# Eight-wide attentions: value products of two key steps sent together, every eighth second-pass product in place of every fourth

## The chip, the cores and the metric

One program runs on the eight cores of one Trainium2 chip. Two cores share one of four batch rows: most sublayers are computed by both in full, the last ones each for its own half of the queries. The metric is the device time of the slowest core, in microseconds (us). Each core has TensorE (PE: products; its weight loads are shown apart as PEld), VectorE (DVE), ScalarE (ACT), GpSimd (POOL) and SyncE (SP, which starts the transfers). An engine works through its own queue in order, and engines wait for one another by semaphores.

## What is computed

Four decoder layers over x of shape 4 x 512 x 128, each of a self-attention, a cross-attention and a feed-forward part, each added to x. Four of the attentions have 16 heads of width 8 and keys of their own; they are what the change touches:

```python
x = x + _L0_attn_ref(_layernorm(x), ...)          # causal, 16 heads of 8
x = x + _L1_attn_ref(_layernorm(x), ...)          # all 512 keys, 16 heads of 8
x = x + _L2_attn_ref(x, ...)                      # causal over a latent, then a window of 32 keys
# in each:
sim  = jnp.einsum('bhid,bhjd->bhij', q, k)        # masked where causal or local
attn = jax.nn.softmax(sim, axis=-1)
out  = jnp.einsum('bhij,bhjd->bhid', attn, v)
```

Two further attentions with heads of 8 (L0_xattn, with squared relu in place of a softmax, and L3_xattn) have only the 77 context keys.

## The kernel before

A softmax here takes two passes. The first pass multiplies queries by keys with queries on the partitions (kind `score`, L1528, plus a mask product L1531 where there is a mask); DVE reduces each row to its maximum (L1742). For each pair of heads PE turns the maxima (`guard`, L1547), and ACT and DVE copy them as an extra row into the queries (L1792, L1750). The second pass multiplies keys by queries with keys on the partitions, maximum subtracted by that row (kind `expo`, L1580, plus mask L1583), and ACT writes the exponentials (L1828) into one of 16 buffers. Four of these lie in tile `p` and twelve in tile `v`, so traces show the same operation under both names. The value product of four heads at one key step (kind `value`, L1619, `value_quad`) uses four strips of 32 columns of the array at a time, four products of two float32 passes each, which the trace shows as eight instructions. It accumulates into one PSUM bank for eight heads; when all key steps of eight heads are in, ACT copies the bank out (`lift`, L1804). A late projection of keys or queries for the next four heads (`spread`; L1121, L1122, L1130, copies L1184 and L1252) is inserted where it falls due.

Queries come 512 at a time. A second-pass step is a tile of 128 keys: four steps for L0_attn, L1_attn and L2_attn_g (in the causal ones with 512, 384, 256 and 128 queries), two steps of two tiles for L2_attn_l, one step (the context) for L0_xattn and L3_xattn.

`plan_quads` (L795) writes out one list of steps, and PE, ACT and DVE each walk through that same list in order (`attend_tensor`, `attend_scalar`, `attend_vector`), skipping what is not theirs. It goes by slots. A slot holds the second-pass products of one step for two heads of a group of four, and of an earlier step for the other two heads: the second pair runs half the steps behind (`skew`, 2 of 4 steps, 1 of 2, 0 of 1). When the second pair has passed a step, the value product of the four heads for it goes into the list `waiting`, with the lift behind it where it is the last. After the second product of the next slot, all that waits is written out. First-pass products are spread between the second-pass ones ahead of their use and run out some slots before the end.

Waits that order this: the second-pass product n waits until the exponentials of n - 2 are done, as there are two PSUM banks for it (L1575 to L1583 stand behind that wait); a first-pass product n waits until DVE has reduced n - 2; a value product waits for its four heads' exponentials; and exponentials n wait, on ACT, until the value product that reads buffer n - 16 is through (`probs_free`, L1000; `THIN_P` is 16).

Of the kernel before, what the change touches and what calls it, by code (L numbers as in the profile page):

```python
# [679 lines left out]
class Attention:  # L680
# [114 lines left out]
    def plan_quads(self):  # L795

        tiles, pairs = self.step_tiles, len(self.units)
        skew = len(tiles) // 2
        slots = []
        for at in range(pairs // 2 * len(tiles) + skew):  # L800
            slot = []
            for odd in range(2):
                q, i = divmod(at - odd * skew, len(tiles))
                if 0 <= q < pairs // 2:
                    slot += [(p, tiles[i]) for p in self.units[2 * q + odd]]
            slots.append(slot)

        scores = [] if self.relu else [(p, t) for p in range(self.heads) for t in self.score_steps]
        per_unit = 2 * len(self.score_steps)
        total = self.heads * len(tiles)  # L810
        lead = per_unit * 3 // 2 if skew else per_unit * 3
        late = [(4 * c - 4 if self.relu else (4 * c - (2, 1)[side == "k"]) * per_unit // 2, (kind, side, c))
                for kind, side, c in self.late]

        ev, done, guards, count, waiting = [], 0, 0, 0, []

        def score(upto):
            nonlocal done, guards
            while done < min(upto, len(scores)):
                project(done)  # L820
                ev.append(("score",) + scores[done])
                if count == 0:
                    ev.append(("warm",))
                done += 1
                if done > (guards + 1) * per_unit or done == len(scores):
                    guard()

        def project(at):
            while late and late[0][0] <= at:
                ev.append(late.pop(0)[1])  # L830

        def guard():
            nonlocal guards
            if not self.relu and guards < pairs and (guards + 1) * per_unit <= done:
                ev.append(("guard", guards))
                guards += 1

        score(per_unit)
        if self.value_scale:
            ev.append(("ka", "out"))  # L840
        score(lead)
        for slot in slots:
            for i, (p, t) in enumerate(slot):
                while not self.relu and guards <= self.unit_of[p]:
                    score(done + 1)
                    guard()
                ev.append(("expo", p, t))
                if self.relu:
                    project(count)
                count += 1  # L850
                score(lead + min(per_unit // 2, count // 2) + count * len(scores) // total)
                if i == 1:
                    while waiting:
                        ev.append(waiting.pop(0))
            for q in {p // 4 for p, t in slot if p % 4 == 3}:
                t = [t for p, t in slot if p == 4 * q + 3][0]
                waiting.append(("value", q, t))
                if t == tiles[-1] and q % 2:
                    waiting.append(("lift", q // 2))
        assert not late and guards == (0 if self.relu else pairs) and done == len(scores)  # L860
        ev += waiting
        return ev
# [1766 lines left out]
```

How the kernel before makes its waits and increments, by code:

```python
    def link(ins):  # L589
        ins.then_inc(sem, 1)
        done[0] += 1
        eng.wait_ge(sem, done[0])
# [18 lines left out]
    def vector(self, e, link):  # L611
# [5 lines left out]
        link(last)  # L617
        for i in range(self.tiles):
            last = e.bn_aggr(co.mv[:, i, :], co.stats[:, i, :])
        link(last)
        if self.kind == "rms":
            link(e.tensor_tensor(sm[:, 4, :], mean, mean, ALU.mult))
            link(e.tensor_tensor(sm[:, 5, :], sm[:, 4, :], var, ALU.add))
            e.tensor_scalar(sm[:, 0, :], sm[:, 5, :], RMS_EPS, None, ALU.add).then_inc(s["variance"], 1)
        else:
            e.tensor_scalar(sm[:, 0, :], var, LN_EPS, None, ALU.add).then_inc(s["variance"], 1)
        e.wait_ge(s["deviation"], 1)
        link(e.reciprocal(sm[:, 2, :], sm[:, 1, :]))
        scale = sm[:, 2, :]
        if self.again is not None:
            link(e.tensor_tensor(sm[:, 3, :], var, scale, ALU.mult))
            link(e.tensor_tensor(sm[:, 4, :], sm[:, 3, :], scale, ALU.mult))
            e.tensor_scalar(sm[:, 0, :], sm[:, 4, :], self.again, None, ALU.add).then_inc(s["variance"], 1)
            e.wait_ge(s["deviation"], 2)
            link(e.reciprocal(sm[:, 5, :], sm[:, 1, :]))
            link(e.tensor_tensor(sm[:, 6, :], sm[:, 5, :], scale, ALU.mult))
            if self.keep is not None:
# [362 lines left out]
    def probs_free(self, e, n):  # L1000
        if self.wide and n >= 4:
            e.wait_ge(self.sub.s["valued"], n - 3)
        elif not self.wide and n >= THIN_P:
```

## Time and profile before

| | us |
|---|---|
| runs of the kernel before | 1022.13 and 1031.91, median 1027.02 |
| the profiled execution: time, span | 1023.5, 1021.7 |
| cores of that execution | 1013.0 to 1021.7 |

The page shows one execution on its slowest core, core 6; times in it are counted from the start of the span. A product's row has its start and its length; the ends of products are modelled, so distances between starts are the better measure. In square brackets stands how long the engine was idle before a row, and after the arrow what ended it. Rows with "x2" or "x8" are merged from that many.

### The profile page before, as it was taken

The page shows a single profiled execution, that of the slowest core. Times are in us where ns is not written, and L with a number is a line of the kernel's source. Part 1 is how long each engine was busy: PE and PEld are TensorE (multiplying, and loading weights), DVE is VectorE, ACT ScalarE, POOL GpSimd, SP SyncE. Part 2 cuts the span into 40 slices and gives each one's busy share as a digit, 9 for nine tenths or more (in the row PEclk, how much of TensorE's full clock was granted, in tenths as well). Part 3 has the DMA queues.
Part 4 walks back from the last instruction along what each step waited for, and adds up shares of the span by engine and source line. Part 5 has one row for each costly group of instructions (what it writes and reads, how often), then busy time and mean ns, then how long its engine had stood idle before and what let it go on. Part 6 is the DMA issues. An engine that isn't in the chain of part 4 may idle for free. (4 is left out here: it accounts for less than half of the span.)

```text
span 1021.7 us, 12945 instructions; the slowest of 8 cores (1013.0 to 1021.7 us)
## 1 busy us (share of the span) xinstructions
PE 891.9 (87%) x4468; PEld 545.7 (53%) x4492; DVE 606.0 (59%) x1387; ACT 515.4 (50%) x1043; POOL 39.9 (4%) x53
## 2 busy tenths in 40 slices
PE   2999878989989889989978998798799988899988
PEld 1565435544434445556633554476355555776667
DVE  2664563667727676776437763754767545884434
ACT  1365553346656766654322554344674516774432
POOL 3100000000003000000020000000200000001000
PEclk9899987978999999999997999789999988999579
DMA  4000200200000000000010001000000030003000
GB/s 132 1 1 1 87 20 13 83 1 1 1 1 24 0 1 1 0 1 1 4 63 0 1 1 56 1 1 9 1 0 1 1 119 1 1 2 154 22 1 5
DMA packets 3485, 20.72 MB, mean 20 GB/s; under 512 B 657, under 2 KB 1246, under 8 KB 2654
## 3 DMA queue, kind: packets, MB, share of 16 engines
q1 hardware_dynamic: 3422, 19.90, 5.7%
q8 instruction: 37, 0.61, 0.3%
q14 instruction: 26, 0.21, 0.1%
HBM read 19.77 MB, written 0.13 MB: 19 GB/s over the span
## 5 line engine op out<-in xcount | busy, mean ns | idle before, releaser
L1828 ACT ACTIVATE p<-ps 128x512 f32<-128x512 f32 (+5 forms) x212 | 111.5, 533 | 112.3 <-PE ps L1577 81.2
L1742 DVE TENSOR_REDUCE guard_thin<-ps 128x1 f32<-128x512 f32 (+4 forms) x256 | 119.6, 494 | 59.9 <-PE ps L1531 44.2
L1603 PE MATMUL ps<-p,v 128*128 128x512 f32 (+5 forms) x368 | 147.8, 500 | 0.0
L1580 PE MATMUL ps<-q_heads,k_parts 128*128 128x512 f32 (+4 forms) x288 | 114.7, 423 | 8.6 <-DVE q_heads L1750 3.1
L554 PE MATMUL ps<-idle,identity_b 128*128 128x512 bf16 x313 | 102.0, 442 | 15.3 <-PEq L1911 9.6
L1528 PE MATMUL ps<-k_parts,q_heads 128*128 128x512 f32 (+4 forms) x256 | 106.4, 435 | 5.0 <-DVE guard_thin L1742 4.4
L1828 ACT ACTIVATE v<-ps 128x512 f32<-128x512 f32 (+4 forms) x180 | 82.3, 474 | 54.8 <-PE ps L1583 37.1
L1575 PE MATMUL ps<-q_high,k_both 128*128 128x512 f32 (+4 forms) x184 | 108.2, 588 | 0.9 <-DVE q_low L1756 0.8
L1742 DVE TENSOR_REDUCE guard_wide<-ps 128x1 f32<-128x512 f32 (+1 forms) x128 | 82.0, 655 | 16.0 <-PE ps L1528 8.8
L1580 PEld LDWEIGHTS ps<-q_heads,k_parts 128*128 128x128 f32 x288 | 59.3, 208 | 55.1 <-ACT v L1828 32.1
L1603 PEld LDWEIGHTS ps<-p,v 128*128 128x128 f32 (+1 forms) x368 | 65.5, 193 | 13.2 <-ACT p L1828 3.4
L1771 DVE RECIPROCAL sums<-sums 128x128 f32<-128x128 f32 x64 | 60.7, 948 | 20.1 <-ACT sums L1808 19.5
L1528 PE MATMUL ps<-k_both,q_high 128*128 128x512 f32 (+1 forms) x128 | 65.4, 517 | 7.6 <-DVE guard_wide L1742 3.1
L1528 PEld LDWEIGHTS ps<-k_parts,q_heads 128*128 128x128 f32 x256 | 54.2, 213 | 24.2 <-DVE guard_thin L1742 17.1
L554 PEld LDWEIGHTS ps<-idle,identity_b 128*128 128x128 bf16 x336 | 35.4, 110 | 56.8 <-issue 38.5
L1577 PE MATMUL ps<-q_low,k_high 65*128 65x512 f32 (+4 forms) x184 | 65.4, 356 | 0.0
L1619 PE MATMUL ps<-v 128*32 128x512 f32 (+4 forms) x432 | 52.7, 472 | 2.2 <-DVE v L1763 1.6
L1575 PEld LDWEIGHTS ps<-q_high,k_both 128*128 128x128 f32 x184 | 35.9, 195 | 25.4 <-issue 19.5
L1395 DVE TENSOR_TENSOR k_both<-ps,k_both 64x512 fp32r<-64x512 f32 (+1 forms) x56 | 32.2, 574 | 28.2 <-ACT k_both L1357 27.2
L1577 PEld LDWEIGHTS ps<-q_low,k_high 65*128 65x128 f32 x184 | 35.6, 194 | 22.5 <-issue 22.5
L1315 PE MATMUL ps<-xt,weights_odd 128*128 128x512 f32 x64 | 34.3, 623 | 7.4 <-DVE q_low L1395 6.2
L1252 ACT ACTIVATE q_heads<-ps 32x512 fp32r<-32x512 f32 (+1 forms) x36 | 19.9, 553 | 39.6 <-PE ps L1130 39.3
(347 smaller groups left out, 1516.8 us busy)
## 6 DMA issues: line engine op xcount, KB each, us to landing
gate_up<-in_L_ffn_gate_up SPq DMA_DIRECT2D x1, 2816.0 KB, 14.8
weights_odd<-in_L_ffn SPq DMA_DIRECT2D x1, 2135.0 KB, 9.9
weights_odd<-in_L_attn SPq DMA_DIRECT2D x1, 2113.0 KB, 8.5
weights_odd<-in_L_xattn SPq DMA_DIRECT2D x1, 2050.0 KB, 7.6
weights_odd<-in_L_ffn SPq DMA_DIRECT2D x1, 1540.0 KB, 8.5
weights_odd<-in_L_xattn SPq DMA_DIRECT2D x1, 1359.0 KB, 6.6
weights_even<-in_L_xattn SPq DMA_DIRECT2D x1, 832.5 KB, 4.5
weights_odd<-in_L_attn_g SPq DMA_DIRECT2D x1, 816.5 KB, 4.6
```

Of the source, the lines that this page charges most:

```text
L554: e.matmul(self.ps[:, bank, :], self.identity_b[:, :], self.idle[:, :], start=True, stop=True, skip_group_check=True)
L1315: last = e.matmul(bank[:, 0:src.shape[1]], w("wq" if kind == "q" else "wk")[:, at], src, start=True, stop=True, skip_group_check=True)
L1395: e.tensor_tensor(low, self.pair_source(kind, pair)[rows, 0:n], high, ALU.subtract).then_inc(s["low"], 1)
L1528: last = e.matmul(bank[:, at:at + m], q[r, qc + qt * 128:qc + qt * 128 + 128], k[r, kc:kc + m], start=True, stop=mask is None, skip_group_ ...
L1575: e.matmul(bank, co.k_both[:, kc:kc + 128], co.q_high[:, qc:qc + m], start=True, stop=False, skip_group_check=True)
L1577: last = e.matmul(bank, co.k_high[0:65, kc:kc + 128], co.q_low[0:65, qc:qc + m], start=False, stop=mask is None, skip_group_check=True)
L1580: last = e.matmul(bank, co.k_parts[:, kc:kc + 128], co.q_heads[:, qc:qc + m], start=True, stop=mask is None, skip_group_check=True)
L1603: last = e.matmul(ps[:, VALUE_BANK + g % 2, first:first + m], co.v[0:keys, self.v_cols(pos, t)], self.probs(n)[0:keys, place], start=opens ...
L1619: last = e.matmul(co.ps[STRIP * i:STRIP * i + STRIP, VALUE_BANK + q // 2, first:first + m], co.v[:, self.v_cols(4 * q + i, t)], self.probs ...
L1742: last = e.tensor_reduce(g[:, qt:qt + 1], bank[:, i * LOCAL:i * LOCAL + m], AX.X, ALU.max, negate=True)
L1771: link(e.reciprocal(sums, sums))
L1828: e.activation(self.probs(n)[0:keys, 0:m], bank, ACT.Exp, scale=self.scale).then_inc(s["probs"], 1)
```

## The change

The list `waiting` is written out only when it holds at least two value products, where there is a skew and no relu; otherwise at least one, as before.

```diff
@@ plan_quads @@
                 count += 1
                 score(lead + min(per_unit // 2, count // 2) + count * len(scores) // total)
-                if i == 1:
+                if i == 1 and sum(x[0] == "value" for x in waiting) >= (1 if self.relu or not skew else 2):
                     while waiting:
                         ev.append(waiting.pop(0))
             for q in {p // 4 for p, t in slot if p % 4 == 3}:
```

So the order in two slots of a four-step attention, with E for a second-pass product, S for a first-pass product, V for the value product of four heads, goes from

```
E S E S V E S E S | E S E S V E S E S
```

to

```
E S E S E S E S | E S E S V V E S E S
```

## Rows read from the trace of the kernel before

**Rows 1.** The page's first part: busy us, share of the span and instructions of each engine.

```profile
PE 891.9 (87%) x4468; PEld 545.7 (53%) x4492; DVE 606.0 (59%) x1387; ACT 515.4 (50%) x1043; POOL 39.9 (4%) x53
```

**Rows 2.** Stretches of L0_attn, L1_attn, L2_attn_g, L2_attn_l: busy us by engine, granted clock, DMA.

```profile
54.50:98.00 43.50, 41.19 (x303) 24.94 (x306) 25.01 (x49) 26.90 (x60) 0.00 (x0) 1.00 0.00 1
243.00:298.00 55.00, 51.86 (x253) 21.73 (x251) 32.06 (x49) 36.96 (x67) 0.00 (x0) 1.00 0.00 1
577.00:624.00 47.00, 44.01 (x338) 26.13 (x337) 24.74 (x49) 28.35 (x67) 0.00 (x0) 1.00 0.00 1
671.00:703.00 32.00, 28.85 (x290) 25.04 (x288) 16.21 (x48) 14.67 (x33) 0.00 (x0) 0.89 0.01 2
```

**Rows 3.** Waits, L1_attn: who waited for whom, us in total, times, longest.

```profile
ACT v L1828 <- PE ps L1580: 9.8, 12, 1.2
DVE guard_thin L1742 <- PE ps L1528: 8.4, 10, 1.0
...
PE ps L1580 <- ACT v L1828: 0.9, 2, 0.5
```

**Rows 4.** In order of time, L1_attn: start, length, engine, line, operation, [idle before].

```profile
260.74 0.40 PE L1528 MATMUL ps<-k_parts,q_heads 128*128 128x512 f32 x1
...
261.06 1.07 PE L1619 MATMUL ps<-v 128*32 128x512 f32 x8
...
262.06 0.50 PE L1580 MATMUL ps<-q_heads,k_parts 128*128 128x512 f32 x1
...
262.40 0.40 PE L1528 MATMUL ps<-k_parts,q_heads 128*128 128x512 f32 x1
...
262.63 0.39 PE L1580 MATMUL ps<-q_heads,k_parts 128*128 128x512 f32 x1
...
296.38 2.08 PE L1619 MATMUL ps<-v 128*32 128x512 f32 x16
```

**Rows 5.** In order of time, L1_attn, slots with first-pass products.

```profile
270.03 1.06 PE L1619 MATMUL ps<-v 128*32 128x512 f32 x8
...
273.57 0.62 PE L1619 MATMUL ps<-v 128*32 128x512 f32 x2
...
274.02 0.60 PE L1619 MATMUL ps<-v 128*32 128x512 f32 x2
...
274.70 0.60 ACT L1804 ACTIVATE o<-ps 128x512 f32<-128x512 f32 x1 [0.81 <-PE ps L1619]
...
275.34 1.97 DVE L1742 TENSOR_REDUCE guard_thin<-ps 128x1 f32<-128x512 f32 x3 [0.98 <-PE ps L1528]
...
277.74 1.06 PE L1619 MATMUL ps<-v 128*32 128x512 f32 x8
...
279.50 2.58 DVE L1742 TENSOR_REDUCE guard_thin<-ps 128x1 f32<-128x512 f32 x4 [0.71 <-PE ps L1528]
```

**Rows 6.** In order of time, L1_attn, slots without first-pass products.

```profile
288.53 0.62 PE L1619 MATMUL ps<-v 128*32 128x512 f32 x2
...
289.52 0.73 PE L1580 MATMUL ps<-q_heads,k_parts 128*128 128x512 f32 x2
290.06 2.27 ACT L1828 ACTIVATE v<-ps 128x512 f32<-128x512 f32 x4 [0.82 <-PE ps L1580]
...
290.71 0.99 PE L1580 MATMUL ps<-q_heads,k_parts 128*128 128x512 f32 x2 [0.45 <-ACT v L1828]
...
294.72 0.62 PE L1619 MATMUL ps<-p,v 128*32 128x512 f32 x2
```

**Rows 7.** In order of time, L2_attn_g (causal): value products of 384 and 128 columns.

```profile
595.40 0.52 PE L1619 MATMUL ps<-p,v 128*32 128x384 f32 x2
...
596.18 0.38 PE L1580 MATMUL ps<-q_heads,k_parts 128*128 128x256 f32 x1
...
602.38 0.30 PE L1619 MATMUL ps<-v 128*32 128x128 f32 x2
...
602.74 0.50 PE L1580 MATMUL ps<-q_heads,k_parts 128*128 128x512 f32 x1
```

## The prediction

> **What bounds the kernel now.** I read the profile page's first part, then four stretches by engine, then the waits inside them, then the instructions in order of time. The page shows PE busy for 87% of the span with DVE at 59% and ACT at 50% [rows 1]. That average does not say who sets the pace where the change acts, so the four stretches come next: the first, second and third run at a granted clock of 1.00 with PE busy for 94% of their time, while the fourth, the local attention, has 0.89 and 90% [rows 2]. From here E is a second-pass product (L1580, with its mask L1583), S a first-pass product (L1528, with L1531), V the value product of four heads at one step (L1619, eight instructions: each float32 product takes two passes), and "exp" ACT's L1828.
>
> PE is busy but not alone. In L1_attn, ACT waited 9.8 us for E and DVE 8.4 us for S, while PE's second-pass products waited only 0.9 us for exps in that tile [rows 3]. Much of the idle time of ACT and DVE follows a V, during which no new E or S arrives. In order of time: one V fills PE for 1.00 us until the next E [rows 4]; two slots with scores last 277.74 - 270.03 = 7.71 us, with DVE idle for 0.98 and 0.71 us behind the V's at 273.57 and 277.74 [rows 5]; two slots without scores last 294.72 - 288.53 = 6.19 us, with ACT idle for 0.82 us behind a V [rows 6].
>
> **What the change does to the order.** A slot of the plan has four E's; V's formed in slot s used to go out after the second E of slot s+1. Now the queue is emptied only when it holds two, so V's leave in pairs after the second E of every other slot. With four key steps (L0_attn, L1_attn, L2_attn_g) 16 V's make pairs in slots 4, 6, ..., 16 and a last pair at the end, which is a pair already before: 7 pairs in place of 14 single V's. The lifts stay where they were. With two double steps (L2_attn_l) 8 V's make 3 new pairs. The two attentions with one step keep a bound of 1, so nothing changes. No instruction, DMA or byte is added or removed; SP's and POOL's queues are not passed.
>
> **The gain on PE.** S to S or S to E inside a run is 0.23 us (262.40 to 262.63). From S to V it is 0.32, V to E 1.00, and E to the next 0.34. The two passes of a V are 0.45 to 0.46 apart (273.57 and 274.02 [rows 5]), so V alone is 0.92. One V by itself thus costs 0.09 + 0.08 + 0.11 = 0.28 us of switching; in a joined pair the second V pays nothing (the pair at the end takes 2.08 us for 16, against 1.06 for 8, and part of the extra waited for an exp) [rows 4]. In a causal attention V to E is 0.78 us at 384 columns and 0.36 at 128, where passes in proportion to the columns take 0.69 and 0.23; with the 0.09 on the way in that is 0.18 to 0.22, so 0.20 us [rows 7]. Bound of the gain: 7 x 0.28 + 14 x 0.20 + 3 x 0.20 = 5.4 us; for the local attention, whose switches I did not take apart, 0.20 is the causal value.
>
> The Trainium skill (TensorEngine Tiling (Array Packing), Tiling Modes, Key Properties) says that a change of tiling mode drains TensorE; the trace agrees that a switch costs something, 0.20 to 0.28 us for going in and out. With the drain of about 128 cycles that the Trainium skill (TensorE: Matmul & The Clock Gate, Part 2: What happens when you issue a matmul) gives, 24 saved pairs of switches would be an estimated 2.6 us; the bound above goes by the rows.
>
> **The new wait.** Second-pass results lie in 16 buffers, and exp n overwrites that of exp n - 16 only when its V is done (L1000). Heads 4q and 4q+1 enter a slot ahead of the other two of their V, by two slots: the V of exps 4k, 4k+1 used to be issued two exps before reuse. In a pair, the first V is issued one slot later, behind E 4k+17, while exp 4k+16 needs it. So at the head of slots 6, 8, ..., 16, six times per four-step attention and 18 times in all, ACT stands at an exp until PE has passed one more E and the first V. That is no deadlock: E 4k+17 needs only exp 4k+15. Behind that exp on ACT stand the next exps and, in slot 8 of L0_attn and L1_attn, a copy of late keys, 128 x 512 like the lift of 0.60 us [rows 5]. In L2_attn_l reuse comes later than the pair; no wait there.
>
> Price of one wait, in L1_attn: last exp to E 0.10 (290.06 + 2.27/4 against 290.71, rounded up), E to V 0.33 (as S to V, 0.32), V to ACT 1.13 (V at 273.57, the lift that waits for it at 274.70; 0.13 more than V to E), together 1.56 us of ACT idle [rows 4 to 6]. From below it is 0, where PE or DVE is late anyway.
>
> - L1_attn, slots without scores (pairs in 14 and 16): 8 exps of 0.57 = 4.54, plus 1.56, plus 0.19 (the E behind the pair comes at 0.92 + 1.00 and is ready 0.54 later; the second exp is done at 1.13 + 1.14) = 6.29 against 6.19: +0.1 each, +0.2. The second V hides behind the two exps; two idles of 0.82 become one of 1.56.
> - L1_attn, slots with scores (five pairs): DVE sets the pace. Eight reductions of 0.66 and the copy of the maxima, counted like one, are 5.94; before, 0.98 + 0.71 idle make 7.63, and 0.08 more is unplaced. Now DVE runs dry 0.79 and 1.05 us behind a V (275.34 - 0.98 against 273.57, 279.50 - 0.71 against 277.74), say 0.9; behind a pair the next S comes at 1.92 + 0.34 and its reduction 0.43 later (275.34 against 273.57 + 1.34), at 2.69: 1.8 idle, once [rows 4, 5]. 5.94 + 1.8 + 0.08 = 7.82: +0.11 each, +0.55. ACT's own chain, 8 x 0.57 + 0.60 for its copy of maxima + 1.56 + 0.19 = 6.9, stays below [rows 5, 6].
> - The late copy in slot 8: the next E but one waits up to 0.60 more; I take 0.5 in L1_attn, 0.3 in L0_attn, where exps are shorter. From below 0.
> - Causal attentions: PE-bound, ACT has slack. The pair 512 + 384 columns (slots 4, 8, 12, 16) leaves 0.78 us behind the first V, and the blocked exp needs about that (0.13 + 0.57 + 0.10): gain kept, -0.20 each, -0.8. The pair 256 + 128 leaves 0.36 us, and an exp of 256, estimated at 0.38 (a little over half of 0.57), needs 0.13 + 0.38 + 0.10: PE waits 0.25, gain gone [rows 7]. L0_attn -0.8 + 0.3 = -0.5; L2_attn_g -0.8.
> - L2_attn_l: 3 x -0.20 = -0.6.
>
> Sum: 0.2 + 0.55 + 0.5 - 0.5 - 0.8 - 0.6 = -0.65 us. Against the profiled execution (span 1021.7, whole 1023.5 us) that is 1022.9; the median of the runs shown is 1027.0, of two that are 9.8 apart, and would give 1026.4. I say 1024.
>
> **Rivals.**
> *The gain lands whole.* If in all four stretches only PE counts, 5.4 us come off: 1018.1. For it: 94% busy PE, 0.9 us of waiting for exps [rows 2, 3]. Against it: slots without scores, where PE plainly waits for exps (0.45 us in each) [rows 6], and a DVE that idles behind every V [rows 5].
> *The buffer wait decides (slower).* Place: the first exp of slots 6 to 16. Each costs up to 1.56 us; all 18 unhidden are 28 us, less 5.4: +22.7, 1046. It decides once ACT's chain over two slots, 6.9 us in L1_attn with scores, passes the 7.7 that DVE and PE need, that is from 0.8 us of further ACT lateness on; without scores it is at that point already. A half-hidden wait gives 28/2 - 5.4 = +8.6: 1032.
> *The clock.* Two V's and a stalled ACT change how PE's bursts and pauses lie. All three four-step stretches have 1.00 now. In the local one, 0.89 over 32 us means 7 us at the lower level, 1.2 GHz in place of 2.4 [rows 2]; such a spell costs at most half its length, 3.5 us. One in each of the three, two thirds of that each: +7, 1030. The Trainium skill (TensorE: Matmul & The Clock Gate, A second HAM failure mode) tells of kernels whose PE idles briefly between groups and loses clock; no row of the three stretches shows it so far.
>
> **How the numbers follow.** Cancelling within -4 and +5 us (1019 to 1028): 0.5. Gain lands: 0.2. Buffer wait decides: 0.25, of which 0.04 beyond 2%. Clock: 0.05. 2%, about what a measurement of this kernel can tell from no change, is 20.5 us: the largest gain of the rows is a quarter of that, so faster has 0.01, slower 0.04, the rest 0.95. The range takes in the whole gain from the lower of the two runs shown (1022.1 - 5.4 = 1017, with some of the spread of the runs below it) and the half-hidden wait at the top: 1015 to 1035.
>
> **What would show it.** V's in groups of 16 in slots 4 to 16, 7 + 7 + 7 + 3 pairs more: the order. No switch between the two: 0.92 us from first V to second. A wait of exp for L1619, 18 times, absent before, of at most 1.6 us: the buffer. Two slots of L1_attn at 7.8 us with scores and 6.3 without; the causal stretches shorter by some 0.5 to 0.8 us. Wrong if the L1_attn stretch grows by over 3 us, if PE waits long for exps in the causal ones, or if a stretch loses its clock of 1.00.

## The result, and the profile after

| | before | after |
|---|---|---|
| median of the runs, us | 1022.95 | 1040.34 |
| ratio, 95% interval | | 1.0158 [1.0131, 1.0186] |
| cores of the profiled execution, us | 1013.0 to 1021.7 | 1032.0 to 1040.9 |

The forecast was 1024, with a range up to 1035: the kernel became slower by 17.4 us, less than 2%, and outside the range. Lengths of attentions below run from the start of an attention's first first-pass product (L1528) to the start of its first L1645, and are read on cores whose die was not slowed in that execution; where an experiment has no ratio, too few of its whole times compare, and its stretches are read instead.

The page's first part for the kernel after answers to [rows 1]: the shares are the same to within one percentage point.

```profile
PE 901.9 (87%) x4492; PEld 551.3 (53%) x4492; DVE 604.7 (58%) x1387; ACT 512.9 (49%) x1043; POOL 39.9 (4%) x53
```

The four attentions as whole stretches, first the kernel before on a core at 1018.9 us (L0_attn, L1_attn, L2_attn_g, L2_attn_l; us, then busy PE, PEld, DVE, ACT, POOL, granted clock):

```profile
33.20:102.70 69.50, 64.85 (x448) 38.89 (x447) 39.78 (x78) 37.89 (x84) 0.00 (x0) 0.99 0.01 1
211.30:297.30 86.00, 80.03 (x338) 35.79 (x336) 53.30 (x87) 48.98 (x88) 0.00 (x0) 0.90 0.00 1
553.20:620.60 67.40, 62.74 (x439) 37.89 (x438) 39.59 (x78) 35.95 (x81) 0.00 (x0) 0.97 0.00 1
651.80:702.70 50.90, 46.09 (x434) 39.06 (x432) 26.73 (x78) 22.25 (x49) 0.00 (x0) 0.89 0.01 1
```

The same view of the kernel after, on a core at 1032.4 us:

```profile
31.90:107.50 75.60, 67.14 (x448) 40.10 (x446) 39.31 (x78) 36.55 (x84) 0.00 (x0) 0.96 0.01 1
215.70:306.40 90.70, 79.87 (x339) 35.61 (x337) 53.05 (x86) 48.34 (x88) 0.00 (x0) 0.91 0.00 1
564.10:636.40 72.30, 64.07 (x439) 38.62 (x437) 39.12 (x78) 34.85 (x81) 0.00 (x0) 0.96 0.00 1
667.70:715.20 47.50, 42.43 (x433) 36.81 (x431) 26.73 (x78) 22.13 (x49) 0.00 (x0) 0.95 0.01 1
```

The three four-step attentions grew by 6.1, 4.7 and 4.9 us, 15.7 us together. PE's busy time in them grew by 3.5 us (64.85 + 80.03 + 62.74 against 67.14 + 79.87 + 64.07), so most of the growth is waiting. Part of it is clock: where no half clock falls between the first exponential and the first L1645, L0_attn takes 59.3 us for that before and 63.7 after, and L1_attn 67.7 and 71.4; in L2_attn_g the 57th exponential, with twelve V's sent in either order, comes 50.6 and 54.6 us behind the first. That is 4.4 + 3.7 + 4.0 = 12.1 us of the 15.7 at equal clock. The local attention is not longer; its 50.9 or 47.8 us before depend on its clock.

Who waited, by the page's costliest groups of the kernel after (busy, mean ns | idle before them, and what ended most of it), and by the view of the value products (their waiters):

```profile
L1580 PE MATMUL ps<-q_heads,k_parts 128*128 128x512 f32 (+4 forms) x288 | 118.5, 435 | 14.9 <-ACT v L1828 4.0
L1828 ACT ACTIVATE v<-ps 128x512 f32<-128x512 f32 (+4 forms) x180 | 80.8, 474 | 86.1 <-PE ps L1619 42.5
L1528 PE MATMUL ps<-k_parts,q_heads 128*128 128x512 f32 (+4 forms) x256 | 107.2, 437 | 10.3 <-DVE guard_thin L1742 9.2
...
  ACT v L1828: 42.5, 18
```

The new wait is there 18 times, as worked out, 42.5 / 18 = 2.36 us each in place of 1.56. PE's second-pass products idle for 14.9 us (8.6 before), its first-pass products for 10.3 (5.0 before).

Two pairs of slots of L1_attn after (the V's of slots 8, 10 and 12), which answer to [rows 5], PE's rows and then ACT's, in order of time:

```profile
274.22 1.06 PE L1619 MATMUL ps<-v 128*32 128x512 f32 x8
275.11 0.60 PE L1619 MATMUL ps<-p,v 128*32 128x512 f32 x2
...
276.08 0.50 PE L1580 MATMUL ps<-q_heads,k_parts 128*128 128x512 f32 x1
...
282.45 1.48 PE L1619 MATMUL ps<-v 128*32 128x512 f32 x10
283.35 0.60 PE L1619 MATMUL ps<-p,v 128*32 128x512 f32 x2
...
290.42 1.06 PE L1619 MATMUL ps<-v 128*32 128x512 f32 x8
```

```profile
275.42 0.60 ACT L1828 ACTIVATE v<-ps 128x512 f32<-128x512 f32 x1 [3.72 <-PE ps L1619]
275.91 0.59 ACT L1252 ACTIVATE k_parts<-ps 128x512 fp32r<-128x512 f32 x1
...
283.65 1.09 ACT L1828 ACTIVATE v<-ps 128x512 f32<-128x512 f32 x2 [1.99 <-PE ps L1619]
```

From the first V to the second it is 0.89 and 0.90 us, with no switch between them. ACT stands until the first V is through, with the late copy behind it at 275.91. Two slots take 8.23 and 7.97 us.

### The profile page after: what moved, and what is told of

Same layout as the page of the kernel before. It is cut to its first block and busy times, and to the rows that moved or that the text cites. A ratio compares the mean times of both kernels' runs of the same rounds, so it can differ in the third digit from the quotient of the medians.

```text
span 1040.9 us, 12969 instructions; the slowest of 8 cores (1032.0 to 1040.9 us)
## 1 busy us (share of the span) xinstructions
PE 901.9 (87%) x4492; PEld 551.3 (53%) x4492; DVE 604.7 (58%) x1387; ACT 512.9 (49%) x1043; POOL 39.9 (4%) x53
## 5 line engine op out<-in xcount | busy, mean ns | idle before, releaser
L1580 PE MATMUL ps<-q_heads,k_parts 128*128 128x512 f32 (+4 forms) x288 | 118.5, 435 | 14.9 <-ACT v L1828 4.0
L1828 ACT ACTIVATE v<-ps 128x512 f32<-128x512 f32 (+4 forms) x180 | 80.8, 474 | 86.1 <-PE ps L1619 42.5
L1528 PE MATMUL ps<-k_parts,q_heads 128*128 128x512 f32 (+4 forms) x256 | 107.2, 437 | 10.3 <-DVE guard_thin L1742 9.2
L554 PE MATMUL ps<-idle,identity_b 128*128 128x512 bf16 x336 | 105.5, 432 | 12.2 <-PEq L1911 8.2
L1580 PEld LDWEIGHTS ps<-q_heads,k_parts 128*128 128x128 f32 x288 | 62.5, 219 | 51.6 <-ACT v L1828 28.5
L1528 PE MATMUL ps<-k_both,q_high 128*128 128x512 f32 (+1 forms) x128 | 66.1, 523 | 7.6 <-DVE guard_wide L1742 3.1
L1528 PEld LDWEIGHTS ps<-k_parts,q_heads 128*128 128x128 f32 x256 | 55.5, 217 | 31.5 <-DVE guard_thin L1742 23.7
L554 PEld LDWEIGHTS ps<-idle,identity_b 128*128 128x128 bf16 x336 | 34.9, 109 | 55.4 <-issue 36.3
L1619 PE MATMUL ps<-v 128*32 128x512 f32 (+4 forms) x432 | 54.9, 524 | 2.2 <-DVE v L1763 1.6
L1688 DVE RECIPROCAL sums<-ps 128x16 f32<-128x16 f32 x18 | 4.6, 255 | 65.0 <-PE ps L1645 64.8
## 6 DMA issues: line engine op xcount, KB each, us to landing
gate_up<-in_L_ffn_gate_up SPq DMA_DIRECT2D x1, 2816.0 KB, 15.7
```

The lines of the kernel that those rows point to most:

```text
L554: e.matmul(self.ps[:, bank, :], self.identity_b[:, :], self.idle[:, :], start=True, stop=True, skip_group_check=True)
L1528: last = e.matmul(bank[:, at:at + m], q[r, qc + qt * 128:qc + qt * 128 + 128], k[r, kc:kc + m], start=True, stop=mask is None, skip_group_ ...
L1580: last = e.matmul(bank, co.k_parts[:, kc:kc + 128], co.q_heads[:, qc:qc + m], start=True, stop=mask is None, skip_group_check=True)
L1619: last = e.matmul(co.ps[STRIP * i:STRIP * i + STRIP, VALUE_BANK + q // 2, first:first + m], co.v[:, self.v_cols(4 * q + i, t)], self.probs ...
L1828: e.activation(self.probs(n)[0:keys, 0:m], bank, ACT.Exp, scale=self.scale).then_inc(s["probs"], 1)
```

## The experiments

The plan's slots are counted from 0; "even" and "odd" are the slots in which a pair of V's is issued. Two theories came first: the 16 buffers (their wait is the whole loss), and the order itself.

**Even pairs without the buffer wait.** Two more buffers take the wait away; the rest is the kernel after.

```diff
-    THIN_V, CTX_V, MORE_P, THIN_P = 16 * 32, 8704, 2176, 16
+    THIN_V, CTX_V, MORE_P, THIN_P = 16 * 32, 8704, 2176, 18
-        at = MORE_P + (n % THIN_P - 4) * N
+        at = MORE_P + (n % THIN_P - 4) * N if n % THIN_P < 16 else 9344 + (n % THIN_P - 16) * N
```

> The pairs as in the change, but with 18 buffers for exponentials in place of 16, so that the first V of a pair is through before its buffer is needed again and ACT's new wait goes. Theory A (the buffer wait costs the time, 18 waits of 0.85 us net): back to the kernel before or below it, ratio 0.994 to 1.002 to before, and no wait of exp for L1619. Theory B (the V's of the odd slots used to lie under DVE's work, and in a pair the second V of an even slot lies open on PE; seen as +0.85 us at the first pair, where no buffer wait exists): most stays, ratio 1.010 to 1.016, exps at the first pair of L2_attn_g still 0.85 us late.

Its stretches, in the columns of above (L0_attn, L1_attn, L2_attn_g):

```profile
34.20:106.20 72.00, 64.96 (x448) 40.06 (x447) 39.34 (x78) 37.54 (x84) 0.00 (x0) 0.98 0.00 1
213.40:302.70 89.30, 80.73 (x338) 37.61 (x336) 53.28 (x86) 48.91 (x88) 0.00 (x0) 0.88 0.00 1
558.60:628.20 69.60, 62.62 (x440) 38.75 (x438) 39.15 (x78) 35.61 (x81) 0.00 (x0) 0.97 0.00 1
```

No exponential waits for a V any more, and still the three are 2.5, 3.3 and 2.2 us longer than before: 8.0 us of the 15.7. The other 7.7 (75.6 - 72.0, 90.7 - 89.3, 72.3 - 69.6) came with the buffer wait. Neither share is free of clock: the 3.3 us of L1_attn hold one spell of 3.4 us at half clock more than before, and the 3.6 us by which L0_attn is longer still in the kernel after go with 3.2 us more of it. At equal clock L0_attn takes 59.3, 61.6 and 63.7 us from its first exponential (before, even pairs with 18 buffers, after), and the 57th exponential of L2_attn_g comes at 50.6, 52.9 and 54.6: 4.6 us of order and 3.8 of wait in the two. So the order alone loses about as much as the wait, which no case of the prediction had.

**A shorter ring under the old order.** Twelve buffers, V's one by one (`THIN_P` 12).

> The kernel before with 12 buffers in place of 16: V's stay single, one per slot, but exp n now waits for the V that is issued behind E n+1, as in the change, at nearly every slot of the three four-step attentions (some 13 each). The wait without the pairs. Theory A: at least as much loss as in the change, ratio 1.016 to 1.035. Theory B: the wait is mostly covered by the exps' slack, ratio 1.000 to 1.008.

1096 to 1103 us but for one execution of 1153, beyond both expectations. A ring shorter by four costs far more than the 18 waits of the change. But L0_attn, 87 to 93 us in place of 69.5, holds 22 to 39 us at half clock, and a spell costs up to half its length, so that half or more of the growth can be clock and not the wait's own price: inconclusive as a measure of one wait.

**Pairs in odd slots,** with 18 and with 16 buffers. The first V goes alone, so all later pairs fall one slot later.

```diff
- ... >= (1 if self.relu or not skew else 2):
+ ... >= (1 if self.relu or not skew or not any(x[0] == "value" for x in ev) else 2):
```

> 18 buffers, and pairs that go out in odd slots (5, 7, ..., 15; the first V goes alone in slot 3), where the guard's products and copies fall, in place of even ones. Theory A: as e1, ratio 0.994 to 1.002. Theory B: V's leave the even slots, where PE is late, and lie in the odd ones, where DVE is: clearly less than e1, ratio 0.993 to 1.006. A third reading (two V's in a row starve DVE wherever they stand): as e1 under B, 1.010 to 1.016.

> Pairs in odd slots with the 16 buffers of the change, so with the buffer wait. Theory A: as the change, ratio 1.013 to 1.019. Theory B: 0.995 to 1.008, a little above e3.

With 18 buffers L0_attn, L1_attn and L2_attn_g take 68.6, 85.4 and 66.1 us: now they are shorter than before, by 0.9, 0.6 and 1.3 us. The same pairs, one slot later, and the sign turns. With 16 buffers (ratio to before 1.0107 [1.0046, 1.0168]) the three are 71.0, 89.7 and 68.0 us, so the wait costs here too, 1.9 us in L2_attn_g. The same kernel with more executions:

> Pairs in odd slots with 18 buffers once more, for an interval. By the stretches of the first look (L0_attn -0.3, L1_attn -0.6, L2_attn_g -1.3, L2_attn_l about -0.4 us) ratio 0.996 to 0.999 to the kernel before. If pairs starve DVE in any slot, 1.003 or more.

Ratio 0.9914 [0.9862, 0.9967], less than 2%, and the lowest of this study. The whole times do not show how much of it the order is: in the same series the kernel with two more buffers alone, whose stretches are those of before, has 0.9959 (below). What the stretches show is 0.9 + 0.6 + 1.3 = 2.8 us, 0.3% of the whole.

**The local attention alone, and 18 buffers alone.** Pairs only where the skew is 1; V's one by one with 18 buffers.

> Pairs only in L2_attn_l, the one attention of the change whose stretch did not grow; the three four-step ones as before. Saved switches alone: -0.4 us, ratio 0.999 to 1.000, and a stretch of L2_attn_l of about 0.4 us less at the same clock. Nothing else may move.

> The kernel before with 18 buffers and single V's: what the buffers do by themselves. No exp waits for L1619 in the kernel before, so ratio 0.998 to 1.002. If it gains more, the buffers and not the order explain e1 and e3.

L2_attn_l takes 50.4 us at a granted clock of 0.89, against 50.9 at 0.89 before: the pairs gain 0.4 to 0.5 us there (0.6 was the forecast). The ratio of the whole is 0.9952 [0.9905, 0.9999], some 5 us, of which this explains a tenth; the rest stays open. Two more buffers without pairs give 0.9959 [0.9905, 1.0014] and the stretches of before (69.4, 85.9, 67.4 us): by themselves they show no gain.

**Is it DVE's reductions?** First theory of the parity: slots set by DVE hide a V. In these three, DVE reduces only 64 of the columns in the three attentions, so that part of the maxima is left out. The single V's have 16 buffers here, the pairs 18.

```diff
-    bank[:, i * LOCAL:i * LOCAL + m], AX.X, ALU.max,
+    bank[:, i * LOCAL:i * LOCAL + (m if self.wide or self.pattern == 'local' else 64)], AX.X, ALU.max,
```

> The kernel before (single V's, 16 buffers) with DVE made light: in L0_attn, L1_attn and L2_attn_g each maximum is taken over 64 columns only, so a part of the computation is left out; PE and ACT do the same work. The base for the next two. Theory B: PE waits less for reductions in the odd slots, so these three stretches get shorter by 1 to 6 us each.

> Even pairs and 18 buffers (as e1) with the light DVE. Theory B (DVE's work in the odd slots used to cover their V's): with the cover gone in both, pairs cost nothing: L2_attn_g and L0_attn 0 to 1.5 us shorter than in e8, against 2.2 and 2.5 longer in e1. Rival (two V's in a row starve ACT, whatever DVE does): still 1.5 to 2.5 us longer than e8.

> Odd pairs and 18 buffers (as e3) with the light DVE. Theory B: no more difference between odd and even slots, stretches of L0_attn and L2_attn_g within 0.7 us of e9. If the slot still matters, by over 1.5 us.

The theory fell. With DVE busy for 23.8 in place of 39.6 us of L2_attn_g, that stretch takes 62.0 us with single V's, 63.8 with even pairs and 61.0 with odd ones; L0_attn 65.2, 66.7 and 64.2. The signs stay, and most of the size; DVE's copies, and ACT's, are still there. These quiet runs also show where a V lies hidden. Here is odd slot 3 of L2_attn_g with single V's, PE's rows, then ACT's and DVE's:

```profile
560.09 0.31 PE L1580 MATMUL ps<-q_heads,k_parts 128*128 128x128 f32 x1
...
560.64 0.62 PE L1619 MATMUL ps<-p,v 128*32 128x512 f32 x2
...
561.64 0.44 PE L1580 MATMUL ps<-q_heads,k_parts 128*128 128x384 f32 x1
...
561.96 0.42 PE L1528 MATMUL ps<-k_parts,q_heads 128*128 128x384 f32 x1
...
562.91 0.48 PE L1580 MATMUL ps<-q_heads,k_parts 128*128 128x512 f32 x1
```

```profile
559.60 1.19 ACT L1252 ACTIVATE q_heads<-ps 32x512 fp32r<-32x512 f32 x2 [0.60 <-PE ps L1130]
560.81 0.59 ACT L1792 ACTIVATE q_heads<-ps 1x512 fp32r<-1x512 f32 x1
561.30 0.25 ACT L1828 ACTIVATE v<-ps 128x128 f32<-128x128 f32 x1
...
559.60 1.38 DVE L1184 CAST q_heads<-ps 32x512 fp32r<-32x512 f32 x2 [0.84 <-PE ps L1130]
561.00 0.23 DVE L1742 TENSOR_REDUCE guard_thin<-ps 128x1 f32<-128x64 f32 x1
561.26 0.68 DVE L1750 CAST q_heads<-ps 1x512 fp32r<-1x512 f32 x1
```

And the same slot with even pairs, where the V has left for slot 4, PE's rows and then DVE's:

```profile
556.06 0.30 PE L1580 MATMUL ps<-q_heads,k_parts 128*128 128x128 f32 x1
...
556.49 0.42 PE L1580 MATMUL ps<-q_heads,k_parts 128*128 128x384 f32 x1
...
557.26 0.44 PE L1528 MATMUL ps<-k_parts,q_heads 128*128 128x384 f32 x1 [0.28 <-DVE guard_thin L1742]
...
558.61 0.47 PE L1580 MATMUL ps<-q_heads,k_parts 128*128 128x512 f32 x1
...
559.88 0.62 PE L1619 MATMUL ps<-p,v 128*32 128x512 f32 x2
...
560.76 0.49 PE L1619 MATMUL ps<-p,v 128*32 128x384 f32 x2
```

```profile
555.57 1.38 DVE L1184 CAST q_heads<-ps 32x512 fp32r<-32x512 f32 x2 [0.84 <-PE ps L1130]
556.98 0.23 DVE L1742 TENSOR_REDUCE guard_thin<-ps 128x1 f32<-128x64 f32 x1
557.24 0.68 DVE L1750 CAST q_heads<-ps 1x512 fp32r<-1x512 f32 x1
557.95 0.36 DVE L1742 TENSOR_REDUCE guard_thin<-ps 128x1 f32<-128x64 f32 x2
```

Count both from the slot's first E (560.09 and 556.06). Without the V the next E comes at 0.43 in place of 1.55 us, 1.12 earlier. Then first-pass products wait for reductions, which stand on DVE behind the copies of late queries and of maxima, 1.38 and 0.68 us long, and by slot 4's first E (128 x 512) it is 2.55 against 2.82: only 0.27 us are left of the 1.12. In slot 4 there are no copies, and the extra V costs 0.88. With whole reductions (the kernel before against even pairs with 18 buffers) less still comes back: slot 4 of L2_attn_g opens with its 13th exponential 12.43 and 12.42 us behind the first, and the 15th, behind the V's, comes at 14.47 and 15.33. In L2_attn_g every odd slot from 1 to 11 holds the copy of two heads' maxima (ACT L1792 and DVE L1750), slots 3 and 7 late queries too; no even slot does.

**Moving the copies, and not the V's.** If the copies decide, shifting them by one slot must turn the sign. Four more first-pass products ahead of the first slot do that; all V's stay in their slots, with their columns. All three have 18 buffers.

```diff
-        lead = per_unit * 3 // 2 if skew else per_unit * 3
+        lead = (per_unit * 2 if skew == 2 else per_unit * 3 // 2) if skew else per_unit * 3
```

> Value products one by one, 18 buffers, and in the three four-step attentions the first-pass products start four ahead of where they stood. So the copies of the maxima (L1792, L1750) and most late copies (L1252, L1184), which stood in the odd slots (1, 3, 5, ...), now stand in the even ones. It is the base for the next two runs; its own stages may move by up to 2 us either way against singles with the old lead, as four first-pass products come before the first slot and not in the last. Both theories expect the same of it.

> As the run before, with pairs in the even slots, as the change has them. Theory of the copies: a value product costs little in the slot where ACT copies maxima and late queries, since the exponentials behind these copies hold PE up anyway; pairing in the even slots lost because it took value products out of the slots with copies. With the copies in the even slots too it gains: L0_attn and L2_attn_g shorter than in the run before by 0.3 to 1.5 us, L1_attn between 1.0 shorter and 0.5 longer. Rival (it is the columns: the pair 512 + 384 in one slot and 256 + 128 in another, or the place at which new heads enter, which the lead does not move): L0_attn and L2_attn_g longer by 1.5 to 2.5 us, L1_attn by 2 or more, as with the old lead.

> As before, with pairs in the odd slots. Theory of the copies: the sign turns, L0_attn and L2_attn_g are longer than with single products by 0.5 to 2.5 us. Rival (columns, or where heads enter): shorter by 0.5 to 1.5 us, as with the old lead.

The stretches L0_attn and L2_attn_g, with singles, then even pairs, then odd pairs:

```profile
31.90:104.30 72.40, 67.00 (x451) 39.61 (x451) 39.91 (x78) 37.35 (x84) 0.00 (x0) 0.98 0.00 1
558.90:628.90 70.00, 64.02 (x442) 37.82 (x441) 39.56 (x78) 35.65 (x81) 0.00 (x0) 0.99 0.00 1
```

```profile
33.90:104.30 70.40, 65.03 (x451) 39.89 (x450) 39.94 (x78) 37.54 (x84) 0.00 (x0) 0.98 0.00 1
558.30:629.90 71.60, 66.21 (x443) 40.26 (x441) 39.74 (x78) 35.90 (x81) 0.00 (x0) 0.93 0.00 1
```

```profile
32.00:104.90 72.90, 66.08 (x452) 40.10 (x450) 39.69 (x78) 37.28 (x84) 0.00 (x0) 0.99 0.00 1
563.60:635.20 71.60, 64.00 (x444) 38.89 (x442) 39.44 (x78) 35.69 (x81) 0.00 (x0) 0.98 0.00 1
```

Single V's lose by the early start itself, more than the 2 us allowed for: L0_attn takes 72.4 us against 69.5, L2_attn_g 70.0 against 67.4. Against these, even pairs gain 2.0 us in L0_attn and odd ones lose 0.5. In L2_attn_g odd pairs lose 1.6, but even ones do too, against the expectation: that row has a granted clock of 0.93 in place of 0.99, 8.6 us more at half clock (0.14 x 71.6 against 0.02 x 70.0). In L1_attn even pairs take 88.9 us against 87.8, where at most 0.5 more was expected. A reading that leaves out most spells parts order from clock. It goes from the start of an attention's first exponential to the start of its first L1645, when all sixteen V's are out in every order (us; * with one spell of 3.4 us at half clock more than the single V's of the same lead):

| copies in | order | L0_attn | L1_attn | L2_attn_g |
|---|---|---|---|---|
| odd slots | single | 59.4 | 70.6 | 56.4 |
| odd slots | even pairs | 61.6 | 74.0* | 58.6 |
| odd slots | odd pairs | 58.3 | 70.1 | 55.1 |
| odd, 64 columns reduced | single | 55.4 | 62.0 | 52.3 |
| odd, 64 columns reduced | even pairs | 57.0 | 64.3 | 53.9 |
| odd, 64 columns reduced | odd pairs | 54.5 | 63.0* | 51.4 |
| even slots | single | 58.6 | 67.1 | 57.4 |
| even slots | even pairs | 57.0 | 68.1 | 57.0* |
| even slots | odd pairs | 59.8 | 71.1* | 58.7 |

With the copies in even slots, pairs in even slots gain 1.6 us in L0_attn and 0.4 in L2_attn_g in spite of the spell (1.9 against a core on which the single V's have one too, at 58.9); pairs in odd slots lose 1.2 and 1.3. So the sign turns in both causal attentions, for both parities. In L1_attn it turns for odd pairs (-0.5 to +4.0, the latter with a spell); even pairs still end 0.3 to 1.0 us behind the single V's (67.3 and 68.1, on cores with as much half clock in another place), where with the old lead they ended 3.4 behind with a spell: a smaller loss, and no gain shown. The slot of the copies decides, not the columns of a pair, and not the slots in which new heads enter, for neither moved. What moved with the copies is PE's own work for them (L1547, and the late projections L1121 to L1130), and which of the two engines' copies weighs more was not tried; that it is the copies, and not this work, rests on the waits in the rows of slot 3.

## Why the prediction was wrong, step by step

- *The order of the plan, no switch inside a pair, 18 new waits.* As forecast: 0.89 us from first V to second, 18 waits. The Trainium skill (TensorEngine Tiling (Array Packing), Tiling Modes, Key Properties) has a change of tiling mode drain TensorE. The rows agree that a joined pair saves one: it takes 1.86 us to the next E (274.22 to 276.08), where one V took 1.00 [rows 4]. But a saving is worth what the slot is short of, and that was the next step.
- *"Causal attentions: PE-bound, ACT has slack", and with it "gain kept".* This step failed, and with it the sign. I read 94% busy as PE setting every slot. Even slots are PE's; odd ones hold the copies, behind which reductions and exponentials, and so PE's next products, have to wait. A V there lies in time that PE would wait anyway: 1.12 us taken out gave back 0.27, while 0.88 put into the next slot cost 0.85 (the exponential after it); with whole reductions it was 0.01 and 0.86. In place of -0.5 and -0.8 us the order alone made +2.5 in L0_attn and +2.2 in L2_attn_g.
- *L1_attn, slots with scores, +0.11 for two.* Right for some of them only. From the V of slot 10 to that of slot 12 it is 7.71 us before, 7.82 with even pairs and no wait, and 7.97 after (all of these on cores at full clock there). But not all of the five are like that: from slot 12 to 14, where the first-pass products run out, it is 7.28 before and 8.02 with even pairs, and from slot 6 to 8, with the late copies of slot 7, 10.11 and 10.99. The DVE idle of 1.8 us behind a pair was right (1.69 and 1.82 us in the trace after).
- *The late copy in slot 8, 0.5 in L1_attn.* From slot 8 to 10 it is 7.71 us before, 7.87 with even pairs and no wait, 8.23 after: 0.36 for wait and copy together.
- *L1_attn, slots without scores, 6.29.* 6.34 measured (6.20 before), so the number was right. It was 6.34 without the wait too, so the 1.56 us of the working are not what set it.
- *The buffer wait, hidden in the causal attentions.* Mis-sized: 2.36 us each by the trace, and 3.6, 1.4 and 2.7 us of the three attentions, 7.7 in all, clock included. My terms for it were 0.2 + 0.5 + 0.3 = 1.0, and the gain of 6 x 0.20 = 1.2 that it was to take from the pairs of 256 + 128 columns. The rival "buffer wait decides" had the place and the sign. That the 17.4 us lie between its 8.6 and its 22.7 is luck, for half of the loss is not the wait's, and its 5.4 us of gain on the other side never came.
- *The clock,* a chance of 0.05, took part. A spell at half clock of at least 3.4 us near the end of the attention is there after on seven of the eight cores in L0_attn, on four in L1_attn and on all in L2_attn_g; before, on none. "All three have 1.00" held for the windows of [rows 2] only: L1_attn as a whole had 0.90 before, by spells in its first half.
- *The local attention, -0.6.* -0.4 to -0.5: right.

So of the 15.7 us, 8.0 came with the order and 7.7 with the wait, and some 3.6 of both (15.7 - 12.1, an estimate) is clock that they brought along; L1_attn grew by more than the 3 us that were named as a sign of being wrong. The local attention gave 0.4 back. On the slowest core of the profiled execution L0_attn and L2_attn_g take 78.7 and 74.4 us, 3.1 and 2.1 more than the rows above, with 11 and 8 us more at half clock; how much of the 17.4 us is such spells was not taken apart.

## What to carry to other kernels

A busy share of 94% does not say that each piece of work on that engine costs its length. Before work is moved inside a repeated pattern, take the pattern apart by its slots, find in each which engine ends last, and price the work by the slot that it leaves and the one that it enters; here, moving it out of a slot that waits for another engine's copies into one that is full was a loss, and the same move by one slot the other way a gain in the causal attentions. An issue order and the depth of its ring of buffers belong together: the pairs needed two buffers more, and the two buffers alone changed no stretch. And two orders are compared where both have done the same work: at the 53rd exponential, the first of slot 14, even pairs have sent ten V's and single ones eleven.

## What the runs showed of the hardware that was not expected

*The price of a spell at half clock.* Two cores of the run with early copies and single V's differ in L0_attn by one spell of 3.4 us; the 53rd exponential, counted from the first, comes at 52.15 against 50.59 us: 1.56, a little under half the spell.

*Where they begin.* In L2_attn_g after, on the slowest core (us, busy PE, PEld, DVE, ACT, POOL, granted clock):

```profile
625.00:630.00 5.00, 3.57 (x22) 2.45 (x22) 1.95 (x3) 3.04 (x8) 0.00 (x0) 0.96 0.00 0
630.00:634.00 4.00, 3.85 (x25) 1.93 (x24) 0.00 (x0) 1.30 (x4) 0.00 (x0) 0.50 0.00 0
634.00:638.00 4.00, 3.93 (x16) 2.62 (x20) 0.00 (x0) 2.09 (x5) 0.00 (x0) 0.50 0.00 0
```

PE had been busy for 71% (3.57 of 5.00 us) ahead of the fall, in slots that wait for the buffer, and at 0.50, the lower of its two levels, it is busy for 96% and still falls behind. The Trainium skill (TensorE: Matmul & The Clock Gate, A second HAM failure mode) tells of a kernel that loses clock because PE idles briefly between groups of products, and these rows fit with it. But with even pairs and 18 buffers PE is busy for the same 3.57 us of 5.00 near the same place, and L2_attn_g has no spell from there to its end:

```profile
613.60:618.60 5.00, 3.57 (x29) 2.08 (x22) 1.95 (x3) 2.07 (x5) 0.00 (x0) 1.00 0.00 0
```

So the idle time ahead does not tell by itself where a spell begins, and no run here changed it alone.

*How exact a repeated pattern is.* On cores with the same clock, the start of the 53rd exponential of L2_attn_g agrees within 0.05 us on all eight cores before (48.27 to 48.32), so that effects of 0.3 us per slot can be read from one profile, where whole executions differ by more than 10 us.
